# First convolution's rows scaled once, their parts copied from SBUF; the input in two transfers, the first head's tiles ahead

**Profile.** The page is one execution under the profiler, slowest core; times in us unless marked ns, Lnnn a source line. Parts: engine busy times, 40 slices in busy tenths (PEclk is TensorE's granted clock), DMA queues, the critical chain, the costliest instruction groups (busy, mean ns, idle before and its releaser), DMA issues.

```text
span 868.8 us, 9995 instructions
## 1 busy us (share of the span) xinstructions
PE 819.4 (94%) x4046; PEld 491.9 (57%) x4046; DVE 594.7 (68%) x953; ACT 522.8 (60%) x417; POOL 27.3 (3%) x36
## 2 busy tenths in 40 slices
PE   7999977999989899998999999999999999989996
PEld 3232211333225333332478885778888888878886
DVE  3889878886658776768973245786698687855233
ACT  5999999999997799997876511011011110135530
POOL 0000000003000000000010000000000000000001
PEclk9899999999999999999999999999999999999999
DMA  5777764433343578764000000000000000000001
GB/s 220 293 291 288 281 235 174 178 159 137 142 165 126 220 269 289 287 247 165 24 1 1 1 0 1 1 0 1 1 1 1 0 1 1 1 1 0 25 25 49
DMA packets 17820, 93.44 MB, mean 108 GB/s; under 512 B 1904, under 2 KB 7024, under 8 KB 7152
## 3 DMA queue, kind: packets, MB, share of 16 engines
q1 hardware_dynamic: 17232, 92.68, 28.6%
q10 hardware_dynamic: 544, 0.13, 0.1%
HBM read 57.16 MB, written 35.65 MB: 107 GB/s over the span
## 4 chain that ended last, share of the span: by engine, by line
PE 51%; ACT 33%; issue 7%; DVE 7%; DMA 0%; POOL 0%; ACTq 0%; POOLq 0%; DVEq 0%
PE ps L1555 13%; PE ps L1528 13%; PE ps L1428 12%; ACT big L408 10%; ACT big L415 6%; ACT x_now L408 4%; PE ps L1457 3%; ACT x_now L430 3%; ACT x_now L415 2%; ACT x_now L436 2%; PE ps L1496 2%; PE ps L1285 1%; ACT big L430 1%; PE ps L1507 1%; ACT big L436 1%
## 5 line engine op out<-in xcount | busy, mean ns | idle before, releaser
L589 ACT ACTIVATE f_all<-f_all 128x1024 f32<-128x1024 f32 x32 | 33.8, 1057 | 207.6 <-DVE f_all L1042 205.8
L647 DVE TENSOR_TENSOR big<-big,adj_t 128x1024 f32<-128x1024 f32 x88 | 101.9, 1220 | 24.7 <-ACT big L415 24.7
L1555 PE MATMUL ps<-node_a,f_all 128*128 128x257 f32 x512 | 115.5, 383 | 2.5 <-ACT f_all L589 2.5
L1528 PE MATMUL ps<-big 128*128 128x256 f32 x512 | 111.8, 379 | 0.0
L1555 PEld LDWEIGHTS ps<-node_a,f_all 128*128 128x128 f32 x512 | 97.5, 192 | 17.1 <-issue 2.7
L1239 PE MATMUL ps<-big,node_b 128*64 128x512 f32 x352 | 87.7, 619 | 17.8 <-DVE big L647 17.7
L1528 PEld LDWEIGHTS ps<-big 128*128 128x128 f32 x512 | 96.7, 190 | 12.9
L533 ACT ACTIVATE wide<-adj_t 128x1024 fp32r<-128x1024 bf16 x64 | 65.5, 1086 | 43.4 <-PE ps L1428 34.5
L1285 PE MATMUL ps<-big,node_b 128*64 128x512 f32 x264 | 90.1, 601 | 0.8 <-DVE big L682 0.8
L408 ACT ACTIVATE big<-f_all,f_half 128x2048 f32<-128x2048 f32 x44 | 85.5, 1987 | 0.1
L415 ACT ACTIVATE big<-big 128x2048 f32<-128x2048 f32 x44 | 81.4, 1894 | 0.1
(11 more groups left out here) (226 smaller groups left out, 1163.4 us busy)
## 6 DMA issues: line engine op xcount, KB each, us to landing
big<-odd_heads SPq DMA_DIRECT2D x25, 1024.0 KB, 4.8
odd_heads<-big SPq DMA_DIRECT2D x22, 1024.0 KB, 4.1
node_a<-in_adjT SPq DMA_DIRECT2D x16, 1024.0 KB, 5.2
odd_heads<-x_now SPq DMA_DIRECT2D x10, 1024.0 KB, 4.2
f_all<-odd_heads SPq DMA_DIRECT2D x7, 1024.0 KB, 4.8
x_now<-in_x SPq DMA_DIRECT2D x1, 2048.0 KB, 8.3
w_all<-in_weights SPq DMA_DIRECT2D x1, 1792.0 KB, 9.5
out<-x_now SPq DMA_DIRECT2D x3, 512.0 KB, 2.9
```

The costliest lines, as they stand in the source:

```text
L647: v.tensor_tensor(tile[:, o:o + N // 2], tile[:, o:o + N // 2], adj_t[:, t % NB, o:o + N // 2], ALU.mult).then_inc(mask_done, 1)
L1528: mm = pe.matmul(ps[:, k % 4, b * ICH:(b + 1) * ICH], feat_1[:, f, (2 * k + b) * P:(2 * k + b + 1) * P], feat_2[:, f, n * ICH:(n + 1) * IC ...
L1555: mm = pe.matmul(ps[:, 4 + b, 0:F + 1], prob_t[:, n % 2, j, b * P:(b + 1) * P], vals[:, j, :], start=j == 0, stop=j == NB - 1)
```

**Timings so far.**

| what | value |
|---|---|
| time, median of 3 runs | 873.25 us (872.96 to 873.38) |
| the profiled execution | 870.59 us, its span 868.8 us |
| mean granted clock of TensorE | 0.986 of full speed |
| busy: TensorE / VectorE / ScalarE | 819.4 / 594.7 / 522.8 us |
| chain that ended last | TensorE 51%, ScalarE 33%, issue 7%, VectorE 7% |
| `wide` copy of ScalarE, 128x1024 (L533) | mean 1086 ns |
| mask product of VectorE, 128x1024 (L647) | mean 1220 ns |

**Reference program.**

```python
# layer 0: attention over 4 heads of 64 features
Xw  = einsum('hnd,hde->hne', Xh, W)
f1  = einsum('hnd,hd->hn', Xw, V[:, 0, :, 0]); f2 = einsum('hnd,hd->hn', Xw, V[:, 1, :, 0])
sig = sigmoid(f1[:, :, None] + f2[:, None, :])
att = masked_softmax(adj * sig, adj != 0)            # twice the same pattern, averaged
Xn  = batchnorm(att @ Xw)
emb = batchnorm(elu(Xn @ We.T + be) + Xn)
Yc  = elu((att @ emb) @ W.T)
out = batchnorm(elu(Yc @ Wd.T + bd) + Yc)
x   = layernorm(x + out)
# layer 1: graph convolution
A_  = adj + I; d = rsqrt(A_.sum(1))
x   = layernorm(x + relu((d[:, None] * A_ * d[None, :]) @ x @ W1))
# layer 2: full attention with 2 * adj added to the scores; layer 3: one more graph convolution
```

**Change tried.** The first 1 MB of xT comes in two transfers of 1024 columns, and the first two f1 products wait for the first alone; the weights of ScalarE's queue have a semaphore of their own; 9 and 6 filler products stand where 6 and 12 stood. For tiles 0 and 1 ScalarE does two tanhs, then two exps, the even halves first. The last batch normalisation writes 512, 512 and 1024 columns. For the first convolution ScalarE writes the scaled rows (times d) once into `scaled`, in fp32, and copies them to `high`; VectorE subtracts `high` from `scaled`, in place, in one operation a group. The kept rows `x_now` of group 0 are written after that group's copy, those of groups 1 to 3 after all groups' copies, between the next chunk's `wide` copies, and the second chunk's products wait for three of them. The statistics have a slot for each group.

```diff
@@ -92,13 +92,13 @@
...
         bn_b = sb("bn_b", [P, FB])
-        ln_st = sb("ln_st", [P, 2, GB, 6])
...
+        ln_st = sb("ln_st", [P, NG, GB, 6])
...
         col_max = sb("col_max", [P, 2, ICH])
@@ -128,6 +128,7 @@
...
         low_0 = big_r[0][:, :, :]
+        scaled = big[:, 0:NB * F].rearrange("p (b f) -> p b f", b=NB)
         low_1 = nc.alloc_sbuf_tensor_at("w_r", [P, (NG - 1) * GB, F], F32R, offset=base["w_all"])[:, :, :]
@@ -255,6 +259,10 @@
...
+        def tile_count(t, h2):
+
+            return t + 2 * h2 + 1 if t < 2 else 2 * t + h2 + 1
+
         def fill_bank(k):
@@ -290,7 +298,8 @@
...
             sp.dma_start(v0_s[:], v0rep.rearrange("h p e -> p h e")).then_inc(in_h, 16)
-            sp.dma_start(x_t[0], xT[0:P, :]).then_inc(in_x[0], 16)
+            sp.dma_start(x_t[0][:, 0:N // 2], xT[0:P, 0:N // 2]).then_inc(in_half, 16)
+            sp.dma_start(x_t[0][:, N // 2:N], xT[0:P, N // 2:N]).then_inc(in_x[0], 16)
             sp.wait_ge(in_x[0], 16)
@@ -364,7 +373,7 @@
...
             for g in range(NG):
-                ln_power(0, g, g % 2)
+                ln_power(0, g, g)
             with pool.Fori(0, NG) as g:
@@ -380,8 +389,8 @@
...
         def _(act):
-            act.dma_start(v1_s[:], v1.rearrange("c p e -> p c e")).then_inc(in_h, 16)
-            act.dma_start(wbd_x[:, :, 0:P], wbd.rearrange("c p e -> p c e")).then_inc(in_h, 16)
+            act.dma_start(v1_s[:], v1.rearrange("c p e -> p c e")).then_inc(in_v, 16)
+            act.dma_start(wbd_x[:, :, 0:P], wbd.rearrange("c p e -> p c e")).then_inc(in_v, 16)
@@ -410,7 +419,7 @@
...
-                act.wait_ge(tanh_done, 2 * t + h2 + 1)
+                act.wait_ge(tanh_done, tile_count(t, h2))
                 tile = tiles[t % SLOTS][h2]
@@ -477,9 +486,11 @@
...
             for h2 in range(2):
-                tanh(0, h2)
-                exp(0, h2)
-            for t in range(1, STEPS):
+                for t in range(2):
+                    tanh(t, h2)
+                for t in range(2):
+                    exp(t, h2)
+            for t in range(2, STEPS):
                 for h2 in range(2):
@@ -536,23 +547,54 @@
...
                 widen(0, p)
-            for t in range(NG):
+            def scale_rows(t):
+
+                act.wait_ge(high_scaled, t + 1)
+                act.wait_ge(full["l0"], 8 if t % 2 else 4)
+                for b in range(GB):
+                    o = (b % 2) * F
+                    ins = act.activation(scaled[:, GB * t + b, :], ps[:, 2 * t + b // 2, o:o + F], ACT.Identity,
+                                         scale=high_rs[:, t, b:b + 1], bias=high_shift[:, t, b:b + 1])
+                ins.then_inc(scaled_ready, 1)
+                act.wait_ge(scaled_ready, t + 1)
+                act.activation(high[0][:, GB * t:GB * (t + 1), :], scaled[:, GB * t:GB * (t + 1), :], ACT.Copy)\
+                    .then_inc(high_ready, 1)
+
+            def keep_rows(t):
+
                 act.wait_ge(ln_shift_ready, t + 1)
...
                     ins = act.activation(x_now[:, GB * t + b, :], ps[:, 2 * t + b // 2, o:o + F], ACT.Identity,
-                                         scale=ln_rs[:, t % 2, b:b + 1], bias=ln_shift[:, t % 2, b:b + 1])
+                                         scale=ln_rs[:, t, b:b + 1], bias=ln_shift[:, t, b:b + 1])
                 ins.then_inc(ln_done, 1)
-                act.wait_ge(high_scaled, t + 1)
-                for b in range(GB):
-                    o = (b % 2) * F
-                    ins = act.activation(high[0][:, GB * t + b, :], ps[:, 2 * t + b // 2, o:o + F], ACT.Identity,
-                                         scale=high_rs[:, t % 2, b:b + 1], bias=high_shift[:, t % 2, b:b + 1])
-                ins.then_inc(high_ready, 1)
+
+            scale_rows(0)
+            keep_rows(0)
+            for t in range(1, NG):
+                scale_rows(t)
+
+            def take_ax(layer, m):
+
+                for c in range(FB):
+                    act.wait_ge(full["ax"], FB * (NC * layer + m) + c + 1)
+                    if c == 0 and m:
+                        act.wait_ge(full["z"], 2 * (NC * layer + m))
+                    act.activation(ax_chunk[layer][:, c, :], ps[:, ax_bank(m) + c, :], ACT.Copy).then_inc(kept["ax"], 1)
...
                 for m in range(NC):
+                    if layer == 0 and m == 0:
+                        keep_rows(1)
+                        widen(0, WIDE)
+                        widen(0, WIDE + 1)
+                        keep_rows(2)
+                        take_ax(0, 0)
+                        keep_rows(3)
+                        for k in range(2, WIDE):
+                            widen(0, WIDE + k)
+                        continue
                     if m + 1 < NC:
@@ -615,7 +657,7 @@
...
             v.wait_ge(full["wv"], 1)
-            v.wait_ge(in_h, 64)
+            v.wait_ge(in_v, 32)
             v.tensor_copy(wv0_s[:], ps[:, 7, :].rearrange("p (h e) -> p h e", h=H)).then_inc(kept["wv"], 1)
@@ -641,7 +683,7 @@
...
-                v.wait_ge(exp_done, 2 * t + h2 + 1)
+                v.wait_ge(exp_done, tile_count(t, h2))
                 tile = tiles[t % SLOTS][h2]
@@ -719,9 +761,9 @@
...
                 step(bn_affine(power, gain, shift, bn_a, bn_b))
-                for o in (0, N // 2):
+                for o, e in ((0, CH), (CH, N // 2), (N // 2, N)):
                     for c in range(FB):
-                        cols = buf[:, c, o:o + N // 2]
+                        cols = buf[:, c, o:e]
                         v.tensor_scalar(cols, cols, bn_a[:, c:c + 1], bn_b[:, c:c + 1], ALU.mult, ALU.subtract)\
@@ -917,14 +959,17 @@
...
+                if not layer:
+                    v.wait_ge(high_ready, g + 1)
+                    v.tensor_tensor(low_0[:, GB * g:GB * (g + 1), :], scaled[:, GB * g:GB * (g + 1), :],
+                                    high[0][:, GB * g:GB * (g + 1), :].bitcast(F32), ALU.subtract).then_inc(low_ready, 1)
+                    return
                 v.wait_ge(ln_done, g + (NG * ln + 1))
...
                                     ALU.mult).then_inc(high_ready, 1)
-                else:
-                    v.wait_ge(full["l0"], 8 if g % 2 else 4)
                 v.wait_ge(high_ready, g + (NG * layer + 1))
@@ -939,7 +984,7 @@
...
                     o = (b % 2) * F
-                    ins = v.bn_stats(ln_st[:, g % 2, b, :], ps[:, 2 * g + b // 2, o:o + F])
+                    ins = v.bn_stats(ln_st[:, g, b, :], ps[:, 2 * g + b // 2, o:o + F])
                 ins.then_inc(ln_stats, 1)
@@ -948,16 +993,14 @@
...
                 v.wait_ge(ln_rstd, t + 1)
-                v.scalar_tensor_tensor(ln_shift[:, t % 2, :], ln_mv[:, t % 2, :, 0], -1.0, ln_rs[:, t % 2, :],
+                v.tensor_tensor(high_rs[:, t, :], ln_rs[:, t, :], dinv[:, 0, t, :], ALU.mult).then_inc(high_rs_ready, 1)
+                v.scalar_tensor_tensor(ln_shift[:, t, :], ln_mv[:, t, :, 0], -1.0, ln_rs[:, t, :],
                                        ALU.mult, ALU.mult).then_inc(ln_shift_ready, 1)
-                v.tensor_tensor(high_rs[:, t % 2, :], ln_rs[:, t % 2, :], dinv[:, 0, t, :], ALU.mult).then_inc(high_rs_ready, 1)
                 v.wait_ge(high_rs_ready, t + 1)
-                v.scalar_tensor_tensor(high_shift[:, t % 2, :], ln_mv[:, t % 2, :, 0], -1.0, high_rs[:, t % 2, :],
+                v.scalar_tensor_tensor(high_shift[:, t, :], ln_mv[:, t, :, 0], -1.0, high_rs[:, t, :],
                                        ALU.mult, ALU.mult).then_inc(high_scaled, 1)
                 if t + 1 < NG:
-                    if t:
-                        v.wait_ge(ln_done, t)
-                    ln_measure(0, t + 1, (t + 1) % 2)
+                    ln_measure(0, t + 1, t + 1)
                 if t:
@@ -991,6 +1034,7 @@
...
+            v.wait_ge(ln_done, NG)
             gcn_tail(0, 1)
@@ -1164,15 +1208,16 @@
...
             pe.wait_ge(consts, 1)
-            keep_warm(0, 6)
-            pe.wait_ge(in_h, 64)
+            keep_warm(0, 9)
+            pe.wait_ge(in_h, 32)
             for h in range(H):
...
             mm.then_inc(full["wv"], 1)
+            pe.wait_ge(in_v, 32)
             for c in range(FB):
...
             mm.then_inc(full["wv"], 1)
-            keep_warm(0, 12)
+            keep_warm(0, 6)
             def f1_chunk(h, i, bank):
@@ -1192,8 +1237,10 @@
...
             pe.wait_ge(kept["wv"], 2)
-            pe.wait_ge(in_x[0], 16)
+            pe.wait_ge(in_half, 16)
             for i in range(NC):
+                if i == NC // 2:
+                    pe.wait_ge(in_x[0], 16)
                 f1_chunk(0, i, i).then_inc(full["f1"], 1)
@@ -1404,7 +1451,7 @@
...
                     keep_warm(7, 8, free=False)
-                pe.wait_ge(bn_done, 2 * (k // 4) + 2)
+                pe.wait_ge(bn_done, 2 * min(k // 2, 2) + 2)
                 for b in (2 * k, 2 * k + 1):
@@ -1459,6 +1506,8 @@
...
                 for m in range(NC - layer):
+                    if layer == 0 and m == 1:
```

(12 more changed lines are left out.)

**Effect.** The edit hardly moved the run time (-0.39%).

| kernel | median us | lowest to highest | executions |
|---|---|---|---|
| before, timed beside the kernel after | 872.13 | 867.16 to 873.51 | 9 |
| after | 868.54 | 867.26 to 869.40 | 9 |

The ratio after to before is 0.9961, with a 95% interval of 0.9948 to 0.9975: 0.39% faster, between 0.25% and 0.52%. In us the medians differ by 3.6. The two profiled executions differ by less: 867.91 against 870.59 us, spans 866.1 against 868.8 us.

The account below looks back on a forecast made before the run. The prediction took the chain of waits as the bound, through ScalarE at the start and TensorE's wait for split rows at the first convolution. Start -1.3 and convolution -0.4 sum to -1.7 us: 871.6 us, range 870.4 to 872.9.

Parts of the forecast that it names:

- the three extra ones: Start, TensorE: nine fillers end near 5.4 instead of 4.35 us, so the weight products begin about 0.2 us later.
- The first tanh: Start of the first attention pass, ScalarE: expected 1.1 us earlier, with six of the twelve later fillers gone.
- Half of the input: Start: half of the input should have landed by the time the fillers are done.
- Two tanhs and two exps in a row: First attention pass, ScalarE: eight instructions take 14.8 us, 0.45 us less than before.
- ScalarE's wait for tile 0's products: First attention pass: the first odd mask comes later, so the fourth tile's tanh waits 0.25 us for tile 0's attention products.
- the start's gain: Start through the first attention pass: 1.3 us less in all.
- The convolution: Start of the first convolution, where TensorE waits for its split rows: 0.4 us less remains.
- The first scaled rows: First convolution: start as before, as two small operations use up the finer normalisation's 0.25 us.
- group 0's parts are ready earlier: First convolution: group 0 ready 1.3 us earlier, most of it lost to waits for kept rows and group 1's remainder.
- The second chunk's wait for the kept rows: First convolution: ends near 460.25 us, just ahead of TensorE.
- The strongest way to a slower time: Late first mask meets TensorE's low clock, each first tile waits, second chunk also waits for kept rows: 875.3 us.

**Why the prediction was wrong.**

The prediction said 871.6 us, 1.7 us less than 873.25; the kernel took 868.54 us, and 872.13 us before beside it: 3.6 us less. Of the 3.1 us between forecast and time, 1.1 us lie in the starting point, a median of three executions, and 1.9 us in the change.

**The main cause, which the prediction missed.** The kernel before runs six filler products ahead of the first weight products, the kernel after nine. The prediction counted the three extra ones as a cost of 0.2 us, and so it took TensorE's clock in the start as the one profile had it: full from the first weight product on. In other executions it isn't. Two executions of one and the same kernel (the one before, with 27 fillers in three later gaps) differ by 2.5 us in the start alone: the weight products took 2.08 us in one and 1.16 in the other, the twelve fillers behind them 4.06 and 2.61, and the two took 869.84 and 867.33 us as a whole. With nine fillers instead of six, and nothing else changed, that kernel's median fell from 869.56 to 867.49 us, and its longest execution was 868.40 instead of 870.54 us. So of the 3.9 us between the kernels before and after with the later gaps filled, 2.1 us come from three filler products. That this is also the largest part of the 3.6 us without those fillers is not shown by itself, but fits the start's part of the change alone: it took 869.03 us against 872.17 us before, 3.1 us less.

The Trainium skill's page "TensorE: Matmul & The Clock Gate", section "What's actually happening", says that the gate's observation runs by itself and isn't restarted by a kernel, so that the point of the rise moves from run to run. The traces agree that it moves, and here the move cost 2.5 us between two executions of one kernel.

**The first tanh, 1.1 us earlier: right in size, with two errors that cancel.** It came at 12.45 us instead of 13.49 in the profiled executions. The prediction let nine fillers of 0.46 us end near 5.4 us; from 1.61 us they would end at 5.75, and they ended at 5.63, so the weight products came 0.43 us later on the chain of waits (5.63 against 5.20), not 0.2. But these products then took 0.98 us instead of 1.16, and the fillers behind them 1.31 instead of 2.61. Half of the input was there in time, but in this execution the whole of it was too (by 7.82 us, the first head's products starting at 8.27). In the kernel with the start's part alone the whole came at 8.74 us and the products started at 7.96: only there did the split save time, up to 0.8 us.

**Two tanhs and two exps in a row, 0.45 us less: about right.** The first pair of tanhs takes 3.90 us and the first pair of exps 3.60 us, where tanh and exp in turn took 7.84 us for the four: 0.34 us less. The later fours were paired before too, and take 7.39 us.

**ScalarE's wait for tile 0's products, put at 0.25 us: mis-sized.** The mechanism was right: the first odd mask comes later, and the fourth tile's tanh waits for those products. The wait was 0.96 us in the kernel after, 0.81 us in the kernel with the start's part alone, and none in the kernel after with the later fillers. In all three TensorE has 9.45 us without a product ahead of tile 0's, and these begin at the low clock; what differs is when it rises. In the kernel after the first sixteen of them took 3.68 and 1.94 us, with the later fillers 3.25 and 1.07 us, and the mean granted clock from 16 to 36 us was 0.66 and 0.74 (0.83 before). So the end of the first attention pass came 0.33 us earlier in one profiled execution, while in the one without this wait the start's gain was kept: its chain stood 1.45 us ahead of the kernel before with the same fillers, and the forecast was 1.3.

**The convolution, 0.4 us: near.** The first scaled rows were to start as before, since the finer normalisation's 0.25 us would be spent on two small operations; they came 0.2 us earlier, counted from the normalisation's columns (6.93 against 7.15 us). From there to the convolution's weight product it was 23.40 us instead of 23.80, which is the 0.4 us forecast: one wait for the kept rows of group 0 and one for group 1's remainder take back most of the 1.3 us by which group 0's parts are ready earlier. The second chunk's wait for the kept rows cost nothing: three groups of them were written by 457.78 us, and the first chunk's products ended near 458.2. Alone, this part took 871.99 us against 872.17, which by itself resolves nothing; its 0.6 us are read from the chains.

**The strongest way to a slower time (875.3 us: the late first mask meets TensorE at its low clock, and each of the first tiles waits)** had the right meeting and the wrong consequence. Only one tile waited: at full clock TensorE takes two times 1.94 and 1.06 us for a tile's products, where ScalarE takes 7.39 us for its tanhs and exps, so it catches up at once.

**Low stretches behind the start.** One on the chain costs 1.7 us: 16 product records at the encoder's end took 5.35 instead of 3.65 us. The profiled execution before had two, the one after had one. They are worth filling (27 filler products took 2.6 us off the median before and 2.9 us after), but as both kernels gain alike, they don't explain the difference between the two.

In sum, with the later gaps filled: 869.56 us, minus 2.1 for three fillers ahead, gives 867.49; the rest of the start and the convolution take 1.8 us more, to 865.65. By the chains 0.6 us of this are the convolution, which leaves 1.2 us for the rest of the start: six fillers fewer behind the weights, the halved input, and the order of tanh and exp. The forecast of 1.7 us has nearly the size of these 1.8 us; the 2.1 us are what it lacked.

What stays open. Why nine fillers bring the rise forward, where it is often late behind six, is shown only as an effect. The length of the idle time behind six doesn't decide it alone: it was 0.79 us in the execution that rose late, and 0.85, 0.94 and 1.10 us in three that rose early. How often the kernel before rises late without the later fillers no trace shows. With them, 11 of 12 timed executions took 868.97 us or more. Without them, the two profiled ones that have the old start (870.59 us, and 870.35 with the convolution's part alone) both rise early, while 16 of 29 took 872.1 us or more. How the start's 1.2 us divide was not tried apart.

**What to carry to other kernels.**

A profile is one execution: where the timed executions fall into groups of 2 to 3 us, find out which group the profiled one is in before a forecast rests on it. Here 870.59 us against a median of 873.25 was the sign that it missed something that the typical execution pays. Filler products ahead of the first real ones can be worth more than their length (here 2.1 us for three of 0.45): let them reach up to the arrival of the data, and judge them by the median and the scatter of many executions, not by one chain. And when work on an engine is put in another order, ask when the first result for the next engine comes, and at which clock that engine will meet it.

**What the runs showed of the hardware that was not expected.**

The granted clock in the profile doesn't show the low level at the start. In the execution of 869.84 us (the kernel before with fillers in three later gaps) it reads 1.00 from the beginning, in the stretches in which the twelve fillers took 4.20 us (2.75 at full clock; the columns are window and length, busy time and count of TensorE, its weight loads, VectorE, ScalarE and GpSimd, then granted clock, DMA share and GB/s):

```profile
0.00:4.00 4.00, 2.39 (x6) 0.74 (x6) 0.00 (x0) 1.28 (x1) 1.85 (x13) 1.00 0.47 121
4.00:8.00 4.00, 3.21 (x14) 2.69 (x14) 0.75 (x2) 0.00 (x0) 0.00 (x0) 1.00 0.67 273
8.00:12.00 4.00, 4.00 (x13) 1.69 (x12) 0.06 (x1) 0.00 (x0) 0.00 (x0) 1.00 0.77 283
```

The mean granted clock misleads with it: 0.992 in this execution and 0.993 in the one that was 2.5 us shorter. There only the duration of a known product tells the level.

And a copy of 128x1024 from SBUF to the rounded type took 1.06 us on ScalarE, where the four scaled rows of 128x256 each out of PSUM took 1.93.
